# Scores in three two-bank pairs, one exponential or maximum per pair, and dense work in small pieces through one bank

## What was changed

- The score banks become a ring of three pairs of two banks. One fill is two matmuls (upper and lower half of PE's rows) behind one wait. One exponential or one maximum reads the pair, 1024 elements per partition in place of 512. The pair is also lent to the transposes of the maxima and of the attention output.
- Dense jobs go through one bank of their own (`one`), after a prologue that uses all seven; a job waits until the job before it has been read out. Value and projection tiles are taken two at a time. The jobs are cut into pieces (for example four for a tile of the second MLP layer), which are dealt to the steps by an estimate of cost and a due step.
- In a step the order becomes scores, maxima, `pv` of the step before, scores, maxima, dense pieces. Before, it was all scores and maxima, dense work, `pv`.
- Items go through all four head groups of the first half of the queries, then of the second. The first half's output projection and normalization then fall into the same unit. Queries, keys and values of the second sequence move from the prologue into the first unit.
- The stores to HBM write the rows in the layout of the loads: six transfers for each block of queries or keys in place of one. A load takes two transfers for the keys and two for half the queries. Four slots hold a half of the queries each; before, three slots held both halves. The values have two buffers.

```diff
+Q_ROWS = (0, 0, 1)
+K_ROWS = (0, 1, 0)
...
+STORES = 16 * len(Q_ROWS) * 2
...
-BANKS = 7
+RING = 3
+PRO = 2 * RING + 1
...
+PIECES = dict(mod=1, rows=1, lnT=1, qk=2, v=2, opT=1, proj=2, fc1=2, fc2=4)
+COST = dict(mod=0.9, rows=0.9, lnT=0.55, qk=0.86, v=0.86, opT=0.6, proj=0.86, fc1=0.86, fc2=0.86)
+GAP = None
+def job(kind, *args):
+    return [(COST[kind], [(kind, *args, p)]) for p in range(PIECES[kind])]
...
+def dense():
+    half = STEPS // 2
+    m = {(u, tb): mlp(u, tb) for u in range(B) for tb in range(TB)}
+    blocks = [(0, 46, [*[x for n in (2, 3) for b in range(B) for x in job("rows", n, b)], (0, [("bias_in", 0, 0, 0), ("bias_in", 0, 0, 1)]),
+                       *weave(norm(1, 0, 0), []), *weave(norm(1, 0, 1), jobs_of("qk", 1, (0, 4, 2, 6))), *jobs_of("qk", 1, (5, 7, 1, 3))])]
+    for u in range(B):
+        p = u * STEPS
+        v = jobs_of("v", u + 1, range(4)) if u == 0 else jobs_of("v", u + 1, (2, 3))
+        blocks += [(p + half + 2, p + STEPS - 4, weave(front(u, 0), v)),
+                   (p + half + 2, p + STEPS, weave(m[u, 0][0], []) + m[u, 0][1] + m[u, 1][0]),
+                   (p + STEPS + 2, p + STEPS + 12, weave(front(u, 1), m[u, 1][1])),
...
-                st = [("st", u, i, s, k) for k in range(4)]
-                sm = [maxima(step, k) for k in range(4)]
-                plan += [st[0], st[1], *sm[0], *sm[1], st[2], st[3], *sm[2], *sm[3], *extra]
...
+    side = [e for n in range(2) for b in range(B) for _, es in job("rows", n, b) for e in es]
+    side += [e for j in (1, 3) for _, es in job("qk", 0, j) for e in es]
+    side += [e for tp in range(4) for _, es in job("v", 0, tp) for e in es]
+    room = -(-len(side) // LEAD)
     for step in range(LEAD):
...
+        plan += [*maxima(step, 0), *maxima(step, 1), *side[:room], *max_rows(step - LAG)]
+        del side[:room]
...
+    for now in range(ALL):
+        u, i, s = now // STEPS, now // KT % ITEMS, now % KT
+        ahead = now + LEAD
+        plan += [("st", u, i, s, 0), *maxima(ahead, 0)]
+        if now > 0:
+            before = now - 1
+            plan.append(("pv", before // STEPS, before // KT % ITEMS, before % KT))
+        plan += max_rows(ahead - LAG)
+        if now > 0 and s == 0:
+            plan.append(("evac", *divmod(now // KT - 1, ITEMS)))
+        plan += [("st", u, i, s, 1), *maxima(ahead, 1)]
+        if s == 1 and now > KT:
+            plan.append(("oT", *divmod(now // KT - 1, ITEMS)))
...
+            if entries[0] is GAP:
+                entries.pop(0)
+                room = min(room, 1.0)
+                break
+            if entries[0][0] and room < entries[0][0] / 2:
+                break
+            cost, events = entries.pop(0)
+            room -= cost
+            plan += events
...
+        pair = [bank(f"pair{i}", TILES) for i in range(RING)]
+        one = bank("one")
+        first_banks = [one[:, :]] + [q[:, t, :] for q in pair for t in range(TILES)]
...
+        def pair_of(e):
+            return pair[turn[e] % RING]
+        def wait_pair(eng, e):
+            if turn[e] >= RING:
+                before = ring[turn[e] - RING]
                 if before[0] == "st":
                     eng.wait_ge(exp_done, counts[before])
-                elif before[0] == "smax":
+                elif before[0] == "sm":
                     eng.wait_ge(mx_out, counts[before])
+                elif before[0] == "mrow":
+                    eng.wait_ge(mrow_out, counts[before])
                 else:
-                    job_taken(eng, before)
+                    eng.wait_ge(o_out, counts[before])
+            else:
+                early_jobs_taken(eng)
+            return pair_of(e)
+        def bank_of(e):
+            n = jobs[e][0]
+            return first_banks[n % PRO] if n < early else one[:, :]
+        def early_jobs_taken(eng):
+            eng.wait_ge(job_act, early_taken["act"])
+            eng.wait_ge(job_dve, early_taken["dve"])
+        def wait_bank(eng, e):
+            n = jobs[e][0]
+            if n == early:
+                early_jobs_taken(eng)
+            elif n > early:
+                job_taken(eng, job_at[n - 1])
+            elif n >= PRO:
+                job_taken(eng, job_at[n - PRO])
             return bank_of(e)
...
+                for block_, part in enumerate((Q_ROWS, K_ROWS)[side]):
+                    at = slice(block_ * HD, (block_ + 1) * HD)
+                    for half in range(2):
+                        g = 2 * cc + half
+                        dst = q_rows[u % 2, th, g, at, :, :] if side == 0 else k_rows[u % 2, g, at, :, th * 512:(th + 1) * 512]
+                        sp.dma_start(dst.rearrange("d h n -> (d h) n"),
+                                     parts[half * HALF:(half + 1) * HALF, k, part, :].bitcast(F32)).then_inc(stored[k], 16)
...
+            def load_queries(u, i):
+                qh, g = divmod(i, GROUPS)
+                wait_stored(("qk", u, g // 2 * 2 + qh))
+                sp.wait_ge(mask_set, masks(u))
+                read_scores(*divmod(item(u, i) - GROUPS, ITEMS))
+                for t in range(TILES):
+                    sp.dma_start(qd[g][t * HALF:t * HALF + ROW_MAX, :, :].rearrange("p h n -> p (h n)"),
+                                 q_rows[u % 2, qh, g, :, t * PAIRS:(t + 1) * PAIRS, :].rearrange("r h n -> r (h n)")).then_inc(q_loaded[g], 16)
...
             def qk(e):
+                _, u, j, k = e
                 side, cc, th = j // 4, j // 2 % 2, j % 2
+                if k == 0:
+                    wait_bank(pe, e[:-1])
+                    pe.wait_ge(weight_in[f"qkv{u // B}"], 16)
+                    job_taken(pe, ("lnT", u, 0, th, CC - 1))
+                mm = pe.matmul(bank_of(e[:-1]), wqkv[u // B][:, k, side * C + cc * P:side * C + (cc + 1) * P],
+                               hT[:, k, th * 512:(th + 1) * 512], start=(k == 0), stop=(k == CC - 1))
+                if k == CC - 1:
+                    mm.then_inc(job_full, 1)
+            def v(e):
+                _, u, tp, half = e
+                if half == 0:
+                    wait_bank(pe, e[:-1])
+                    job_taken(pe, ("lnT", u, 0, tp // 2, CC - 1))
+                t = 2 * tp + half
                 for k in range(CC):
...
+            def sm(e):
                 _, u, i, m = e
-                n = counts[e]
-                h, qt, kh, tile = m // 16, m // 4 % 4, m // 2 % 2, m % 2
-                rows_ = slice(tile * HALF, tile * HALF + ROW_MAX)
-                s = slot(u, i // 2)
+                h, qt, kh, g = m // (2 * TQ), m // 2 % TQ, m % 2, i % GROUPS
                 if m == 0:
-                    pe.wait_ge(loaded[s], 16 * loads(u, i // 2))
-                pe.matmul(wait_bank(pe, e)[:, :], qs[s][rows_, i % 2, h, qt * P:(qt + 1) * P], ks[s][rows_, h, kh * 512:(kh + 1) * 512],
-                          start=True, stop=True).then_inc(mx_full, 1)
+                    pe.wait_ge(k_loaded[g], keys(u))
+                    pe.wait_ge(q_loaded[g], queries(u, i))
+                banks = wait_pair(pe, e)
+                for t in range(TILES):
+                    rows = slice(t * HALF, t * HALF + ROW_MAX)
+                    mm = pe.matmul(banks[:, t, :], qs[g][rows, h, qt * P:(qt + 1) * P], ks[g][rows, h, kh * 512:(kh + 1) * 512],
+                                   start=True, stop=True)
+                mm.then_inc(mx_full, 1)
...
             def st(e):
-                _, u, i, s, n4 = e
-                h, tile = n4 // TILES, n4 % TILES
-                rows_ = slice(tile * HALF, tile * HALF + ROWS)
-                sl = slot(u, i // 2)
-                if s == 0 and n4 == 0:
+                _, u, i, s, h = e
+                g = i % GROUPS
+                if s == 0 and h == 0:
                     k = item(u, i)
                     pe.wait_ge(mrow_in[k % 2], 16 * TILES * PARTS * (k // 2 + 1))
-                pe.matmul(wait_bank(pe, e)[:, :], ks[sl][rows_, h, s * P:(s + 1) * P], qs[sl][rows_, i % 2, h, :],
-                          start=True, stop=True).then_inc(st_full, 1)
+                banks = wait_pair(pe, e)
+                for t in range(TILES):
+                    rows = slice(t * HALF, t * HALF + ROWS)
+                    mm = pe.matmul(banks[:, t, :], ks[g][rows, h, s * P:(s + 1) * P], qs[g][rows, h, :], start=True, stop=True)
+                mm.then_inc(st_full, 1)
...
             def st(e):
-                _, u, i, s, n4 = e
-                h = n4 % TILES * PAIRS + n4 // TILES
+                h = e[-1]
                 n = counts[e]
-                step = (n - 1) // HG
+                step = (n - 1) // PAIRS
                 act.wait_ge(st_full, n)
                 if step >= 2:
                     act.wait_ge(pv_done, step - 1)
-                act.activation(prob[:, step % 2, h, :], bank_of(e)[:, :], ACT.Exp).then_inc(exp_done, 1)
+                act.activation(prob[:, step % 2, h * TILES:(h + 1) * TILES, :], pair_of(e)[:, :, :], ACT.Exp).then_inc(exp_done, 1)
...
+            def sm(e):
```

(222 more changed lines are left out.)

375 lines of the change are left out of this document (182 added, 193 removed).

## What the kernel has to compute

```python
def attention0(h):                       # layer 0, per sequence
    q, k, v = heads(h @ qkv_w.T + qkv_b)
    attn = jnp.where(mask, q @ k.T * HD ** -0.5, -1e9)
    return (softmax(attn) @ v) @ proj_w.T + proj_b

x = x + gate_msa * attention0(modulate(layernorm(x), shift_msa, scale_msa))
x = x + gate_mlp * (gelu(modulate(layernorm(x), shift_mlp, scale_mlp) @ fc1_w.T + fc1_b) @ fc2_w.T + fc2_b)

h1 = x + (softmax(q1 @ k1.T) / 16 @ v1) @ Wp.T + bp     # q1, k1, v1 from sln(x)
out = sln(h1) + h1
```

## Baseline

| | before |
|---|---|
| device time, median of 3 runs | 1047.54 us (1042.82 to 1047.95) |
| profiled execution: its time, its span | 1047.98 us, 1046.0 us |
| PE busy | 998.3 us (95%) |
| DVE busy | 809.6 us (77%) |
| ACT busy | 657.4 us (63%) |
| POOL busy | 213.9 us (20%) |
| HBM traffic over the span | 52 GB/s |
| mean granted PE clock | 0.979 |

### Profiler output for the unedited kernel

How to read it: one execution, slowest core, us unless ns; L and a number is a source line. 1 busy time by engine, 2 the same in 40 slices (tenths; PEclk the granted TensorE clock), 3 DMA queues, 4 the chain that set the end, 5 groups by cost and what they waited for, 6 DMA issues and landing times.

```text
span 1046.0 us, 16257 instructions
## 1 busy us (share of the span) xinstructions
PE 998.3 (95%) x5424; PEld 475.2 (45%) x5424; DVE 809.6 (77%) x1539; ACT 657.4 (63%) x1314; POOL 213.9 (20%) x300
## 2 busy tenths in 40 slices
PE   5799999999999999999999999999999999999995
PEld 3544434334455555554344555545533443433432
DVE  4589899999888676676677976676668789999924
ACT  1012587787567676666656586685567566678782
POOL 5551400000004122123500141131143001100012
PEclk9896999999999999999989999999999999999998
DMA  8544360014110300002612003000028030300001
GB/s 283 139 158 123 77 179 2 2 38 89 32 32 1 62 2 2 1 1 77 178 33 63 2 2 61 2 2 1 2 102 182 2 62 22 67 17 2 2 2 40
DMA packets 27348, 56.04 MB, mean 54 GB/s; under 512 B 5649, under 2 KB 12819, under 8 KB 25599
## 3 DMA queue, kind: packets, MB, share of 16 engines
q1 hardware_dynamic: 26558, 53.29, 20.0%
q10 hardware_dynamic: 708, 1.72, 0.5%
HBM read 35.57 MB, written 18.90 MB: 52 GB/s over the span
## 4 chain that ended last, share of the span: by engine, by line
PE 67%; DVE 12%; issue 7%; ACT 5%; POOL 4%; SPq 3%; DMA 2%; POOLq 0%; ACTq 0%; DVEq 0%
PE acc L598 16%; PE bank L564 16%; PE bank L583 10%; DVE mx L896 8%; PE bank L636 6%; PE bank L646 5%; PE bank L544 4%; PE bank L552 3%; ACT prob L708 2%; POOL gi L1095 2%; PE bank L624 1%; PE bank L607 1%; SPq L463 1%; ACT ge L737 1%; DVE xn L855 1%
## 5 line engine op out<-in xcount | busy, mean ns | idle before, releaser
L896 DVE TENSOR_REDUCE mx<-bank 128x1 f32<-128x512 f32 x1024 | 633.9, 682 | 115.5 <-PE bank L564 106.6
L708 ACT ACTIVATE prob<-bank 128x512 f32<-128x512 f32 x1024 | 528.6, 608 | 175.2 <-PE bank L583 175.0
L564 PE MATMUL bank<-ks,qs 49*128 49x512 f32 x1024 | 321.7, 440 | 15.2 <-DMA ks<-mask_rows 6.5
L598 PE MATMUL acc<-prob,va 128*17 128x512 f32 x2048 | 277.9, 603 | 2.4 <-ACT prob L708 2.4
L583 PE MATMUL bank<-qs,ks 51*128 51x512 f32 x1024 | 238.8, 452 | 1.8 <-DMA qs<-mrow 1.3
L583 PEld LDWEIGHTS bank<-qs,ks 51*128 51x128 f32 x1024 | 104.6, 187 | 237.6 <-ACT prob L708 77.7
L564 PEld LDWEIGHTS bank<-ks,qs 49*128 49x128 f32 x1024 | 140.4, 188 | 139.3 <-ACT prob L708 71.0
L1073 POOL TENSOR_SCALAR mpart<-negm 128x16 fp32r<-128x16 f32 x32 | 6.8, 213 | 392.8 <-DVE negm L903 392.8
L598 PEld LDWEIGHTS acc<-prob,va 128*17 128x17 f32 x2048 | 39.6, 95 | 64.3 <-ACT prob L708 39.6
L544 PE MATMUL bank<-hT,wqkv 128*128 128x512 f32 x128 | 63.0, 633 | 3.3 <-ACT hT L681 3.2
L636 PE MATMUL bank<-hT,wfc 128*128 128x256 f32 x256 | 63.8, 392 | 0.0
(11 more groups left out here) (85 smaller groups left out, 616.7 us busy)
## 6 DMA issues: line engine op xcount, KB each, us to landing
q_parts<-parts SPq DMA_DIRECT2D x16, 512.0 KB, 2.7
k_parts<-parts SPq DMA_DIRECT2D x16, 512.0 KB, 2.7
qs<-q_parts SPq DMA_DIRECT2D x64, 128.0 KB
ks<-k_parts SPq DMA_DIRECT2D x32, 256.0 KB
qs<-q_parts SPq DMA_DIRECT2D x64, 64.0 KB
ks<-k_parts SPq DMA_DIRECT2D x32, 128.0 KB
xs<-in_x SPq DMA_DIRECT2D x4, 512.0 KB, 10.9
qs<-mrow SPq DMA_DIRECT2D x128, 4.0 KB
```

The lines of the kernel that those rows point to most:

```text
L564: pe.matmul(wait_bank(pe, e)[:, :], qs[s][rows_, i % 2, h, qt * P:(qt + 1) * P], ks[s][rows_, h, kh * 512:(kh + 1) * 512], start=True, sto ...
L598: mm = pe.matmul(acc[h * CW:h * CW + VW, :], va[:, s, (i // 2) * HG + h, :], prob[:, (n - 1) % 2, h, :], start=(s == 0), stop=(s == KT - 1 ...
L708: act.activation(prob[:, step % 2, h, :], bank_of(e)[:, :], ACT.Exp).then_inc(exp_done, 1)
L896: dve.tensor_reduce(mx[:, item(u, i) % 2, h * TQ + qt, kh:kh + 1], bank_of(e)[:, :], AX.X, ALU.max).then_inc(mx_out, 1)
```

## Timing with the edit

Run time went up by 16.9%.

The changed kernel takes 1219.26 us (median of 4 runs, 1216.42 to 1233.55) against 1045.18 us for the kernel before (median of 4). The ratio is 1.169, with a 95% interval from 1.161 to 1.178. The profiled execution of after took 1233.55 us and has a span of 1231.4 us; it is the longest of its runs, so times inside it are about 1% long.

The account below looks back on a forecast made before the run. PE's own work was to bound a step: pairs 1.0, product 1.0, dense 1.05, together 3.05 us, taken as 3.2. Gaining about 113 us over 256 steps, less some 6 us for prologue stores, gave 940 us, range 890 to 995.

Parts of the forecast that it names:

- steps without dense work gain nothing: Score steps with no dense piece, 2.59 us each before, were forecast to get no shorter.
- the sum of the reads: Two wide reads a step should cost less than four narrow ones, 2.72 us on DVE and 2.42 on ACT.
- The single dense bank: Rival: each dense job waits about 0.8 us for read-out, steps stay 3.64 us, total 1056 us; slower had chance 0.10.
- Dense work behind the exponential: Dense pieces placed behind a step's second maxima: the exponential covers part of them, where before they stood whole on the path.
- PE's own work without dense pieces: PE's work in a step: four pairs, about 1.0 us by unstaggered spacing, and the product with 1.0 us.
- mean of 1.05 us of dense work: Dense share of a mean 3.64 us step, added to PE's pairs and product to make 3.05 us.
- uneven dealing: Allowance for dense pieces dealt unevenly: 3.2 us a step, not 3.05; gain 0.44 us in 256 steps, about 113 us.
- some 6 us: Prologue: the six stores per block were to give back some 6 us of the gain.

## Afterwards

### Why the prediction was wrong

The prediction was 940 us, between 890 and 995; the kernel takes 1219 us. The main cause is how the change shares out the PSUM banks. Before, seven banks went round for all fills, read out singly. After, the scores have six in three pairs, each freed only by a read of 1.0 or 1.2 us, and the dense work has one. PE runs its list in order and waits for both: a step without dense work grew from 2.59 to 3.03 us, and a second bank for the dense work gave back 48 us.

**What each part costs.** Three removals, one on top of the other, took the changed kernel from 1219 us to the time before. With the small transfers of the row maxima on a queue of their own it took 1193 us, 26 us less. With each exponential and maximum cut to one bank as well it took 1094 us, another 99 us. With a second bank for the dense jobs it took 1046 us, another 48 us. The last two kernels leave out half of the exponentials and maxima, so 1046 us is no time that the change could have had: it shows where the loss lies.

**The score ring: "steps without dense work gain nothing".** This step failed first: they lost 0.44 us. Three pairs and four fills in a step mean that each fill reuses the pair of three fills earlier. Where the product does not stand between the two, PE waits for the whole read. The trace of the changed kernel shows it: scores at 1040.34 us, their exponential of 1.02 us, the maxima into the same pair only at 1041.96, the product, the next scores at 1043.36. In the kernel before the same loop held one narrow exponential (605 ns); a wide one is 0.42 us longer, and the step grew by 0.44 us. With half of each wide read left out, the step took 2.61 us. The prediction compared the sum of the reads with PE's work, engine by engine, and did not follow one pair round. The kernel before with six banks in place of seven, and nothing else changed, takes 1142 us in place of 1044, with steps of 3.08 us. So a bank less costs 98.5 us, before any of the rest of the change.

**The single dense bank: the rival that was named.** The prediction named, as the strongest way to a slower kernel, that each dense job waits about 0.8 us for its read-out, and gave slower a chance of 0.10. In the trace of after PE waits 1.68 us for four read-outs by ACT where two jobs fall into one step. The second bank gave back 48 us, so this rival was true, but the smaller part. The Trainium skill's page "Perfetto Trace Analysis", in the section "Optimizing Tensor Performance", wants independent matmul groups to rotate through different PSUM banks, so that one group's evacuation overlaps the next group's matmuls. The 48 us agree.

**Dense work behind the exponential: right where it happens, mis-sized as a mean.** The prediction let an exponential cover part of each dense piece. A step with one 1.13 us piece of queries went down to 3.37 us, from 3.72 us for one with a 1.13 us piece of values before, 0.35 us less as this mechanism says. But the prediction also took PE's own work without dense pieces as 2.0 us, four pairs of matmuls with about 1.0 us and the product with 1.0. In that step of 3.37 us PE waits for no other engine, and the four pairs take 1.32 us and the product 0.99: 2.31 us. With the prediction's mean of 1.05 us of dense work that is 3.36 us a step in place of 3.05, already more than the 3.2 us that it forecast with uneven dealing allowed for. By this estimate the gain is 72 us in 256 steps and not 113, and the time some 980 us, even with no wait at all. And a mean of dense work does not hold for every step: steps of after take from 1.8 to 15.1 us (before: from 1.6 to 9.8 us). Those without dense work lose 0.44 us, and those with several pieces run into the single bank.

**The start: "some 6 us" longer.** It is 26 us: the scores begin at 118.9 us in place of 92.7. PE has nothing to do from 35.1 to 62.0 us, until the first queries are there, and from 100.5 to 118.9 us, until the first maxima have been written into them. Twelve stores stood ahead of those maxima on SyncE's queue (SPq) in the changed kernel:

```profile
94.02 15.35 SPq L551 DMA_DIRECT2D q_rows<-parts  x12
109.41 2.81 SPq L588 DMA_DIRECT2D qs<-mrow  x4
...
118.93 0.80 PE L699 MATMUL pair<-qs,ks 51*128 51x512 f32 x2 [18.41 <-DMA qs<-mrow]
```

With a queue of their own for the maxima the scores began at 103.8 us. The dense work that the change moved out of the start made the start no shorter. PE's dense matmuls ahead of the first scores fell from 192 to 144, and those in the first unit rose from 44 to 224, taken from the start and from the later units (12.5 us of PE's time became 65.5). The first unit went from 191.2 to 266.9 us. Even in the kernel with half reads and two dense banks, at 1046 us, it takes 236.2 us, while the second and third units there are 17 and 30 us shorter than before.

**The clock.** PE's mean granted clock fell from 0.979 to 0.916 in the profiled executions (0.928 in the median execution of the changed kernel). With levels of 2.4 and 1.2 GHz that makes an estimate of 44 us of the span at the lower level before (2.1% times 2 times 1046) and 207 us after (8.4% times 2 times 1231). Part of that costs nothing, because PE stood: the clock was 0.50 from 100.5 to 119 us. Part falls behind stretches in which PE stood, for example 0.83 from 940 to 960 us, behind the 12.7 us hole. In these runs it goes with the long holes and not with waits as such: the kernel before with six banks, whose 180 waits for an exponential ahead of maxima lasted at most 0.3 us each, kept 0.985 while it lost 98.5 us. Each run that took waits away got clock back (median 0.933 with the own queue, 0.957 with half reads, 0.966 with the second dense bank). What the clock alone costs was not measured apart; it is inside the 26, 99 and 48 us.

**What stays open.** The 99 us hold the waits of the ring for both reads, and also that ACT and DVE had more time for the dense read-outs; with half of the exponentials alone, and the transfers left on SyncE's queue, the kernel took 1165 us, 54 us less than 1219. What the new order of the step and the dealing of the dense pieces cost or gave was not tested apart. Three pairs with a fourth beside them could not be tried: the eight banks are all in use.

### What to carry to other kernels

A wide read that empties two banks at once saves the reader time, and costs depth: count how many fills lie between two uses of the same bank, and follow one bank round (fill, read, next fill) against what PE does meanwhile. A mean of busy time per engine does not show this loop; the steps without other work do. A bank given to one kind of work is a bank taken from another. Small transfers that the next scores wait for (4 KB here) lost time behind stores of 128 KB on the same queue.

### What the runs showed of the hardware

- The maxima's transfers, issued from 920.6 to 923.7 us behind stores on the same queue, released PE only at 936.8 us:

```profile
916.86 3.71 SPq L551 DMA_DIRECT2D q_rows<-parts  x6
920.61 3.06 SPq L588 DMA_DIRECT2D qs<-mrow  x4
...
936.83 0.80 PE L699 MATMUL pair<-qs,ks 51*128 51x512 f32 x2 [12.68 <-DMA qs<-mrow]
```

On GpSimd's queue they landed 1.6 us after issue in the median, and no such hole was left. The Trainium skill's page "DMA: Bandwidth & Descriptors", in the section "Issuing engines are not separate DMA queues", says that issuing from several engines only saves the sequencer's issue time. That time is part of the gain: the twelve stores ahead of the first maxima held SyncE's queue for 15.4 us. But at 923.7 us the issue was over, and 13.1 us passed until PE went on, so a queue of its own also saved a wait behind earlier transfers; the measurement decides. Both together gave 26 us.

- One wide exponential took 1023 ns against 605 ns for half of it, one wide maximum 1226 ns against 680 ns. Behind each other the narrow exponentials were cheaper than that: four took 2.06 us in a step of before, while two wide ones took 1.94 us in a step of after. So the wide exponential saved ACT only 0.12 us a step, and the loop paid 0.42 us for it.

```profile
965.50 2.06 ACT L708 ACTIVATE prob<-bank 128x512 f32<-128x512 f32 x4 [0.53 <-PE bank L583]
```
